# The first mixture of experts in chunks of 288 rows instead of 384

## The edit

The first mixture's tile goes from 128 rows to 96, its chunk of three tiles from 384 rows to 288, and with that the fixed number of chunks from 32 to 9216 / 288 + 8 = 40. The most chunks that one expert can have (`MOST`) goes from 12 to 16. The DRAM tensor of the results has the size that goes with it.

```diff
@@ stage_experts0
     rows, ident, arrive = keep["rows"], keep["ident"], keep["arrive"]
-    NE, R = 8, 128
+    NE, R = 8, 96
     N = 3 * R
     NC = 2 * NTOK // N + NE
     MOST = NTOK // N
@@ build
-            "ys": nc.dram_tensor("ys", [32 * 384, D], F32).ap(),
+            "ys": nc.dram_tensor("ys", [40 * 288, D], F32).ap(),
```

## The computation

```python
def _moe(h, gate_w, w1, w2):
    B, S, D = h.shape
    t = h.reshape(B * S, D)
    logits = t @ gate_w
    top_v, top_i = jax.lax.top_k(logits, TOP_K)          # TOP_K = 2
    gates = jax.nn.softmax(top_v, axis=-1)
    T = t.shape[0]
    combine = jnp.zeros((T, N_EXP), t.dtype).at[jnp.arange(T)[:, None], top_i].add(gates)
    hid = jax.nn.silu(jnp.einsum('td,edh->teh', t, w1))  # w1: 8 x 256 x 512
    ye = jnp.einsum('teh,ehd->ted', hid, w2)             # w2: 8 x 512 x 256
    out = jnp.einsum('te,ted->td', combine, ye)
    return out.reshape(B, S, D)
```

## The kernel as it stood

| what | value |
|---|---|
| median of three runs | 4193.7 us |
| the profiled execution, its own time | 4193.8 us |
| the profiled execution, span | 4192.2 us |
| TensorE (PE) busy | 3591.7 us, 86% |
| VectorE (DVE) busy | 2747.2 us, 66% |
| ScalarE (ACT) busy | 2264.3 us, 54% |
| GpSimd (POOL) busy | 1308.2 us, 31% |

### Profiler output for the unedited kernel

How to read it: one execution, slowest core, us unless ns; L and a number is a source line. 1 busy time by engine, 2 the same in 40 slices (tenths; PEclk the granted TensorE clock), 3 DMA queues, 4 the chain that set the end, 5 groups by cost and what they waited for, 6 DMA issues and landing times. The chain is left out here.

```text
span 4192.2 us, 85856 instructions
## 1 busy us (share of the span) xinstructions
PE 3591.7 (86%) x26342; PEld 3189.2 (76%) x26342; DVE 2747.2 (66%) x6611; ACT 2264.3 (54%) x5774; POOL 1308.2 (31%) x1915
## 2 busy tenths in 40 slices
PE   0399999999999969999999996996666279999989
PEld 0388898989898857777777775995444179999989
DVE  8577777777777756666666665664444654565556
ACT  0388888888888845555555554663222033444433
POOL 0144444444444421222222223222554162000044
PEclk9999999999999979999999998998777589999999
DMA  3533333333333310000000003562010020333333
GB/s 100 143 96 90 88 88 88 92 88 89 88 89 89 95 38 1 11 11 11 6 11 11 11 6 114 193 195 89 28 28 23 0 68 26 124 118 121 100 108 91
DMA packets 195475, 300.21 MB, mean 72 GB/s; under 512 B 29155, under 2 KB 130564, under 8 KB 194386
## 3 DMA queue, kind: packets, MB, share of 16 engines
q0 software_dynamic: 77088, 168.92, 15.3%
q1 hardware_dynamic: 116434, 129.99, 10.0%
q10 hardware_dynamic: 1888, 0.54, 0.1%
HBM read 124.04 MB, written 94.63 MB: 52 GB/s over the span
## 5 line engine op out<-in xcount | busy, mean ns | idle before, releaser
L492 POOL TENSOR_SCALAR attn_prob<-attn_prob,attn_inv_sum 96x288 f32<-96x288 f32 x259 | 259.4, 1002 | 734.8 <-DVE attn_inv_sum L511 734.7
L633 ACT ACTIVATE lat_prob<-lring,lat_neg_max 96x96 f32<-96x96 f32 (+2 forms) x795 | 276.1, 414 | 391.2 <-DVE lat_neg_max L666 391.2
L461 ACT ACTIVATE attn_prob<-ring,attn_neg_max 96x288 f32<-96x288 f32 x777 | 375.0, 487 | 117.7 <-DVE attn_neg_max L505 116.1
L666 DVE TENSOR_REDUCE lat_neg_max<-lring 96x1 f32<-96x96 f32 (+2 forms) x795 | 235.4, 347 | 153.6 <-PE lring L589 151.7
L505 DVE TENSOR_REDUCE attn_neg_max<-ring 96x1 f32<-96x288 f32 x777 | 305.9, 445 | 9.0 <-PE ring L419 2.6
L606 PE MATMUL lat_p_o<-lat_prob_t,lv 96*32 96x288 f32 (+2 forms) x1578 | 307.6, 331 | 0.0
L925 POOL DMA_DIRECT2D k_t<-k_of_pair x524 | 274.9, 532 | 79.2 <-DVE k_of_pair L1108 45.6
L419 PE MATMUL ring<-k_t,q_t 128*96 128x288 f32 x1554 | 273.3, 310 | 5.0 <-DVE q_t L1108 2.2
L588 PE MATMUL lring<-lk_t,lq_t 128*96 128x96 f32 (+2 forms) x1590 | 265.5, 292 | 7.2 <-DVE arr_logits L1663 4.1
L1967 ACT ACTIVATE ex_act<-ex_p_g 128x384 f32<-128x384 f32 (+1 forms) x256 | 123.5, 482 | 272.5 <-PE ex_p_u L126 189.0
L119 DVE TENSOR_TENSOR attn_prob_t<-attn_p_t,attn_prob_t 96x864 fp32r<-96x864 f32 x257 | 268.3, 1044 | 0.0
(11 more groups left out here) (473 smaller groups left out, 11559.5 us busy)
## 6 DMA issues: line engine op xcount, KB each, us to landing
k_t<-k_of_pair POOLq DMA_DIRECT2D x524, 144.0 KB, 3.0
xs<-zero_rows SPq DMA_DIRECT2D x64, 640.0 KB, 3.3
ex_raw<-in_L_ffn_ew POOLq DMA_DIRECT2D x48, 512.0 KB, 4.3
ex_x<-xs SPq DMA_DIRECT2D x32, 384.0 KB, 5.6
ys<-ex_y SPq DMA_DIRECT2D x32, 384.0 KB, 2.6
ex_x<-xs SPq DMA_DIRECT2D x32, 360.0 KB, 5.5
ys<-ex_y SPq DMA_DIRECT2D x32, 360.0 KB, 4.5
sh_x<-rows SPq DMA_DIRECT2D x32, 288.0 KB, 4.0
```

The costliest lines, as they stand in the source:

```text
L461: act.activation(self.prob[:, hd % 2, j], self.scores(hd, j), ACT.Exp, bias=self.neg_max[:, hd % 2, j:j + 1], accum_out=self.row_sum[:, hd ...
L492: pool.tensor_scalar(p, p, self.inv_sum[:, hd % 2, 2:3], None, ALU.mult).then_inc(self.scaled2.sem, 1)
L633: act.activation(self.prob[:, hd % 2, self.row[j]:self.row[j] + TR * (j + 1)], self.place(hd, j), ACT.Exp, bias=self.neg_max[:, hd % 2, j: ...
```

## Expected

TensorE was taken to set the pace: a chunk goes from 9.45 to about 8.05 us, 8.2 with waits, so forty take 328 us against 302 for 32, 26 us more. Predicted 4218 us, range 4208 to 4231.

## Measured

Change in run time: +0.63%.

The changed kernel takes 4227.6 us (median of five runs, 4223.83 to 4232.73); the kernel before 4200.2 us (4188.11 to 4218.34; five runs, three of them those behind the 4193.7 us above). The ratio is 1.0063, with a 95% interval of 1.0033 to 1.0093: slower by 14 to 39 us, 27 by the medians.

A forecast was written before the change was run, and what follows sets the result against it.

The forecast's parts named there:

- TensorE bounds the stage before and after: First mixture: TensorE sets the pace, busy 278.22 of 280 us; weight loads and splits stay hidden on the other engines.
- The down way hardly shrinks: 36 down matmuls a chunk still move 256 weight columns whatever the tile's rows; each loses 0.003 us, 0.1 us a chunk.
- The up way loses 1.1 us a chunk, the turns 0.2: 24 up matmuls lose 0.045 us each, 1.1 us a chunk; the six turns of its rows an estimated 0.2 us.
- Waits give back 0.1 to 0.2 us: Short waits between up matmuls and ScalarE's activations, which shrink less than a quarter, return 0.1 to 0.2 us a chunk.
- The first chunk starts about 1 us sooner: At the start of the first mixture, the first chunk begins perhaps 1 us sooner.
- The sum: Forty chunks of 8.2 us take 328 us, 26 us more; the kernel takes 4218 us, range 4208 to 4231.
- The other side: Chunk time follows its rows: the stage shrinks 6%, kernel about 4175 us; faster by over 0.3% given 0.03.

## Looking back

### Why the prediction was right, and which terms were mis-sized

**The main cause.** The slowdown is made by the down matmuls. Their number is 36 a chunk whatever the chunk's rows, and each moves 256 columns of weights; the rows are only the stationary side. With 40 chunks in place of 32 there are 288 more of them, and a chunk's 36 take 4.28 us with 96-row tiles and 4.39 with 128-row tiles, measured with four psum banks for the way up, where TensorE has no pauses: 40 x 4.28 less 32 x 4.39 is 30.7 us more. The up matmuls, whose moving side is the chunk's rows, save 32 x 4.17 less 40 x 3.20, 5.4 us, and the turns 0.6. A pause on TensorE for ScalarE's reads of a psum bank grows from 0.32 to 0.40 us a chunk, 5.7 us over the stage. Together 30.4 us, which is what the spacing of the chunks shows (40 x 8.32 less 32 x 9.45 us). With the changed kernel's down matmuls cut to about three quarters of their columns (products of the last 80 output columns are left out) and nothing else changed, the stage was 37.9 us shorter and the kernel took 4193.0 us, the time of the kernel before (ratio 0.9988, 0.9978 to 0.9999).

The Trainium skill, page "TensorE: Matmul & The Clock Gate", section "Step-by-step: what each phase is for", describes a matmul as streaming, one column of the moving operand a cycle. The trace agrees in proportion: 256 moving columns cost 0.117 us behind a 96-wide stationary operand and 0.120 behind a 128-wide one, 288 cost 0.133 and 384 cost 0.174, so 0.45 to 0.47 ns a column, where a cycle at the granted 2.4 GHz is 0.42. The same page's section "LDWEIGHTS (loading the stationary operand)" ties the load's time to the stationary operand's columns. Here that load is listed at 0.16 us for 96 columns and 0.19 for 128 in the down matmuls: it falls with the columns as the page says, but by less than in proportion. These loads overlap the matmuls, whose starts lie 0.12 us apart, and with the shorter load a down matmul cost 0.003 us less.

**TensorE bounds the stage before and after.** Right, but for the pause in which it waits for ScalarE. It was busy for 98% of the steady stretch after the change at a granted clock of 1.00, and halving one of the two weight splits on ScalarE and VectorE left the chunk at 8.32 us.

**The down way hardly shrinks.** Right: 0.1 us a chunk was forecast and 0.11 measured.

**The up way loses 1.1 us a chunk, the turns 0.2.** Both a little too large: 4.17 to 3.20 is 0.97, and the turns lose 0.57 - 0.44 = 0.13. The 0.045 us per up matmul came from starts that the trace gives to 0.01 us, over three matmuls; over 24 it is 0.040. The 0.8 us that was put down for six turns is the time until the last of them ends; the next matmul starts 0.57 us after the first, and that is what a chunk pays.

**Waits give back 0.1 to 0.2 us.** The mechanism was right, the size not: with four banks in place of two the chunk became 0.32 us shorter before the change and 0.40 after it, so the pause grew by 0.08 us. In all a chunk was forecast at 8.2 us and took 8.32; over 40 chunks that is 5 us.

**The first chunk starts about 1 us sooner.** It did not: the first turn comes 18.3 us after the matmuls that count the experts' rows in both kernels (2548.30 to 2566.60, 2555.28 to 2573.56). What the new shape does in the first chunks is not shown. The first two gaps between turns add up to 22.0 us before and 22.9 after, but to 20.4 with half a weight split left out, which runs the same chunk shape. TensorE had waited 17.7 us for the first rows, and from the first turn on its granted clock was 0.50, the lower of its two levels (1.2 GHz), for stretches of differing length: 20.7 us in the changed kernel, but with the half split 8.5 us and, after 6.8 us at 1.00, 3.3 us more. A difference of 1 us drowns in that.

**The sum.** 4218 us was forecast, 24 more than 4193.7. Measured are 27 more by the medians and 32.8 more in the stage of the two traces; the mis-sized terms above account for 5 us of the difference, the first chunk for 1, and about 2 lie outside the steady chunks. The interval of the ratio, 14 to 39 us, holds all three figures. That the 27 of the medians lie so near to 24 is in part luck. In the later runs the changed kernel with half a weight split left out, whose chunk still took 8.32 us, took 4230.1 us beside 4194.9 for the kernel before (ratio 1.0085, 1.0060 to 1.0111), 35 us more. The measured 4227.6 us lies inside the range, near its upper end, partly because the kernel before itself was 4200.2 us in the median of all five runs.

**The other side**, that a chunk's time follows its rows and the kernel falls to 4175 us, needed cheaper down matmuls. With those matmuls cut to the columns that would answer to it, the stage lost 37.9 us; the 96-row tile itself took only 0.003 us off each of them.

### What to carry to other kernels

Before a tile is made smaller to waste fewer rows, ask on which side of each matmul the rows stand. Here, on the moving side 288 rows cost 0.133 us a matmul and 384 cost 0.174; on the stationary side a 96-row tile cost 0.117 and a 128-row one 0.120, nearly the same, and every extra chunk pays the full price: 6% fewer rows bought 25% more down matmuls. Where the order of the work puts several blocks in a row onto two psum banks, the pause for the reader of the banks can grow as the blocks get shorter (here from 0.32 to 0.40 us a chunk), and more banks can take it away, as four did here.

### What the runs showed that was not expected

The pause behind two psum banks was worth about twice what one gap in the timeline of the kernel before showed: 0.17 us was read from one place, and four banks took 0.32 us from each chunk. The gaps differ from chunk to chunk, and more than the gap is lost. Two chunks of the kernel before, in the timeline of TensorE:

```profile
2668.19 0.34 PE L126 MATMUL ex_p_g<-ex_x_t,ex_w 128*128 128x384 f32 x1
2668.61 0.41 PE L124 MATMUL ex_p_g<-ex_x_t,ex_w 128*128 128x384 f32 x1
2668.86 0.34 PE L125 MATMUL ex_p_g<-ex_x_t,ex_w 128*128 128x384 f32 x1
...
2677.69 0.34 PE L126 MATMUL ex_p_g<-ex_x_t,ex_w 128*128 128x384 f32 x1
2678.04 0.41 PE L124 MATMUL ex_p_g<-ex_x_t,ex_w 128*128 128x384 f32 x1
2678.29 0.34 PE L125 MATMUL ex_p_g<-ex_x_t,ex_w 128*128 128x384 f32 x1
```

The starts around the pause lie 0.42 and 0.35 us apart instead of 0.174, and the next start comes after 0.25 us both times. In one chunk of the changed kernel the two pairs of blocks up take 2866.51 - 2864.58 = 1.93 and 2868.18 - 2866.51 = 1.67 us where matmuls alone take 1.60. With four banks the kernel before is faster than it was (stage 328.5 against 338.5 us, ratio 0.9985, 0.9973 to 0.9996). The medians vary more than the stages: with four banks in both, the kernels with the old and the new chunks lie 30.2 us apart by their medians and 25.9 by the stage in their traces.
